# Last experts' gates by loads, their sums by features, and the first gates' exponential placed earlier

## What was changed

In the last stage the gates of group 0 are still spread by TensorE, into one bank in place of two. Those of groups 1 to 3 are turned once in f32, stored to a DRAM tensor, and loaded for each unit as a row that is broadcast to 128 partitions, into four buffers in turn, by the queue that also stores the output. `f3_down` becomes one product of 512 columns, with features as rows. At a group's end ScalarE copies the sum from its bank, TensorE turns it back in four transposes and VectorE adds it to X. The shared experts of a group are summed in the same bank as its routed ones. In the first expert layer two groups of tokens are turned, and the second half's logits made, in the loop of units; the masked keys' evictions go behind the exponential.

```diff
-LASTS = [n for n, (e, g) in enumerate(UNITS) if e >= E - 1]
+LASTS = [n for n, (e, g) in enumerate(UNITS) if e == E - 1]
+SUM3 = (6, 5, 4, 6)
...
+        gateT = prbf[0:E * (T - J), 4096:4096 + P]
+        gateB = [que2[:, 0, :], que2[:, 1, :], prbf[:, 3072:3584], prbf[:, 3584:4096]]
+        sumT = prbf[:, 4224:4224 + SEQ]
...
+            def gate_in(r):
+                g, e = divmod(r, E)
+                if r >= E + 4:
+                    sp.wait_ge(*at("f3_sx", r - 3))
+                sp.dma_start(gateB[r % 4], gated[e:e + 1, J * (g - 1):J * g, :].rearrange("a t p -> a (t p)"
+                             ).partition_broadcast(P)).then_inc(sem(f"gate{r % 4}"), 16)
+            def stored(g):
+                sp.wait_ge(*at("f3_acc", g + 1))
                 sp.dma_start(out.rearrange("b (j p) d -> p b j d", p=P)[:, g, :, :], X[:, :, :].rearrange(
                     "p (b j) d -> p b j d", b=B)[:, g, :, :]).then_inc(sem("stored"), 16)
+            sp.wait_ge(*at("f3_cte", 2))
+            sp.dma_start(gated.rearrange("e t p -> t e p"), gateT).then_inc(sem("gated"), 16)
+            sp.wait_ge(*at("gated", 16))
+            for r in range(E, E * G):
+                gate_in(r)
+                if r % E == 4:
+                    stored(r // E - 1)
+            stored(G - 1)
...
-            f0_tokens(2)
             prep_masked()
-            f0_tokens(3)
-            f0_logits(1)
...
+                    if g == 0 and e < 2:
+                        f0_tokens(2 + e)
+                    if g == 0 and e == 2:
+                        f0_logits(1)
...
 
             def f3_rows(k):
 
-                pe.wait_ge(*at("f3_cs", min(k, 1) + 1))
-                if k:
+                pe.wait_ge(*at("f3_cs", k + 1))
+                if k == 0:
+                    for t in range(J):
+                        i = pe.transpose(bb(4)[0:C3, t, :], Csp[:, t, :], identb[:, :])
+                else:
                     pe.wait_ge(*at("f3_lge", 2))
-                    pe.wait_ge(*at("f3_cte", k))
-                for n, t in enumerate((range(0, 4), range(4, 12), range(12, 16))[k]):
-                    i = pe.transpose(bb(7 if k else 4)[0:C3, n, :], Csp[:, t, :], identb[:, :])
+                    i = pe.transpose(bank[7][0:E * (T - J), 0:P], C[:, J:T, :].rearrange("p t e -> p (t e)"), ident[:, :])
                 i.then_inc(sem("f3_ct"), 1)
 
             def f3_up(n):
...
             def f3_down(n):
                 (e, g), s = UNITS[n], n % 2
                 pe.wait_ge(*at("f3_hd", n + 1))
-                if e in (0, E):
-                    wait_for(pe, "f3_acc", sum(m < n for m in LASTS))
+                if (e, g) == (E, G - 1):
+                    pe.wait_ge(*at("f3_cp", 1))
+                mm(bank[SUM3[g]][:, :], w2_l3[:, e, :], hid[:, s, :], e == E, e == E - 1).then_inc(sem("f3_dn"), 1)
+            def f3_turned(g):
+                pe.wait_ge(*at("f3_cp", g + 1))
+                pe.wait_ge(*(at("f3_acc", g) if g else at("f3_cte", 2)))
                 for j in range(J):
-                    i = mm(b4(6)[:, j, :], hid[:, s, j * P:(j + 1) * P], w2_l3[:, e, :], e in (0, E) and j == 0,
-                           e >= E - 1 and j == J - 1)
-                i.then_inc(sem("f3_dn"), 1)
+                    i = pe.transpose(b4(7)[:, j, :], sumT[:, j * P:(j + 1) * P], ident[:, :])
+                i.then_inc(sem("f3_tu"), 1)
 
             def f3_spread(r):
-                g, e = divmod(r, E)
-                pe.wait_ge(*at("f3_cte", 1 if g == 0 else 2 if g < 3 else 3))
-                if r >= 2:
-                    pe.wait_ge(*at("f3_sx", r - 1))
-                else:
-                    pe.wait_ge(*at("f3_lge", 1))
-                spread(4 + r % 2, g, e).then_inc(sem("f3_bc"), 1)
+                pe.wait_ge(*at("f3_cte", 1))
+                if r:
+                    pe.wait_ge(*at("f3_sx", r))
+                spread(4, 0, r).then_inc(sem("f3_bc"), 1)
 
             pe.wait_ge(*at("ld_w_l3", 16 * 6))
             f3_tokens(0)
...
             f3_up(1)
             f3_rows(0)
             f3_spread(0)
-            f3_spread(1)
             f3_down(0)
             for n in range(2, NU):
                 f3_up(n)
-                if n in ROUTED:
-                    r = ROUTED.index(n)
-                    if r + 2 < E * G and r != E - 2 and r != E - 1:
-                        f3_spread(r + 2)
-                if n == 10:
-                    f3_spread(E)
-                    f3_spread(E + 1)
+                if 2 <= n < E + 1:
+                    f3_spread(n - 1)
                 f3_down(n - 1)
+                if n - 2 in LASTS:
+                    f3_turned(LASTS.index(n - 2))
+                if n == 4:
+                    f3_tokens(2)
                 if n == 5:
-                    f3_tokens(2)
-                if n == 6:
                     f3_tokens(3)
                     f3_logits(1)
-                if n == 9:
+                if n == 8:
                     f3_rows(1)
-                if n == 13:
-                    f3_rows(2)
             f3_down(NU - 1)
+            f3_turned(G - 1)
 
 
         @block.scalar
...
             f0_tokens(1)
             f0_squares(3)
             prep_products()
-            f0_tokens(2)
-            prep_masked()
-            f0_tokens(3)
             f0_exp(0)
             act.activation(pad[:, :], ident[:, 0:1], ACT.Silu)
+            prep_masked()
             f0_rows(0)
 
             def f0_unit(g, e):
...
                 act.activation(lg[:, GATES[k], :], lg[:, GATES[k], :], ACT.Exp).then_inc(sem("f3_gexp"), 1)
 
             def f3_rows(k):
-                lo, hi = ((0, 4), (4, 12), (12, 16))[k]
                 act.wait_ge(*at("f3_ct", k + 1))
-                act.activation(CT[:, lo * P:hi * P], bb(7 if k else 4)[0:C3, 0:hi - lo, :].rearrange("p j n -> p (j n)"),
-                               ACT.Copy).then_inc(sem("f3_cte"), 1)
+                if k == 0:
+                    i = act.activation(CT[:, 0:J * P], bb(4)[0:C3, 0:J, :].rearrange("p j n -> p (j n)"), ACT.Copy)
+                else:
+                    i = act.activation(gateT, bank[7][0:E * (T - J), 0:P], ACT.Copy)
+                i.then_inc(sem("f3_cte"), 1)
+            def f3_copied(g):
+                act.wait_ge(*at("f3_dn", LASTS[g] + 1))
+                wait_for(act, "f3_tu", g)
+                act.activation(sumT, bank[SUM3[g]], ACT.Copy).then_inc(sem("f3_cp"), 1)
 
             def silu(n):
                 act.wait_ge(*at("f3_up", n + 1))
...
             f3_rows(0)
             for n in range(2, NU):
                 silu(n)
+                if n - 1 in LASTS:
+                    f3_copied(LASTS.index(n - 1))
+                if n == 4:
+                    f3_tokens(2)
                 if n == 5:
-                    f3_tokens(2)
-                if n == 6:
                     f3_tokens(3)
                     f3_exp(1)
-                if n == 9:
+                if n == 8:
                     f3_rows(1)
-                if n == 13:
-                    f3_rows(2)
+            f3_copied(G - 1)
 
 
         @block.vector
...
                 dve.tensor_copy(Csp[:, ts, 2 * E:3 * E], Cr[:, ts, :]).then_inc(sem(name + "_cs"), 1)
 
             f0_chosen(0)
-            f0_scaled(2)
             f0_squared(3)
             f0_second(0)
-            f0_scaled(3)
+            f0_scaled(2)
             f0_weights(0)
             split("f0", c, HALVES[0])
+            f0_scaled(3)
 
             def f0_clamped(g, e):
 
...
                 cg(dve.scalar_tensor_tensor(lg2[:, ts, :], oh[:, 0, ts, :], MASKED, lg[:, ts, :], ALU.mult, ALU.add))
                 top(cg, lg2[:, ts, :], oh[:, 1, ts, :], 3, ts)
                 cg(dve.tensor_tensor(oh[:, 0, ts, :], oh[:, 0, ts, :], oh[:, 1, ts, :], ALU.add))
-                cg(dve.tensor_tensor(C[:, ts, :], oh[:, 0, ts, :], lg[:, ts, :], ALU.mult))
-                split("f3", cg, ts)
+                if k:
+                    dve.tensor_tensor(C[:, ts, :], oh[:, 0, ts, :], lg[:, ts, :], ALU.mult).then_inc(sem("f3_cs"), 1)
+                else:
+                    cg(dve.tensor_tensor(C[:, ts, :], oh[:, 0, ts, :], lg[:, ts, :], ALU.mult))
+                    split("f3", cg, ts)
 
             def f3_hidden(n):
                 dve.wait_ge(*at("f3_silu", n + 1))
                 dve.tensor_tensor(hid[:, n % 2, :], mlpg[:, n % 2, :], bank[2 + n % 2][:, :], ALU.mult
                                   ).then_inc(sem("f3_hd"), 1)
 
-            def f3_sum(n):
-                (e, g), k = UNITS[n], LASTS.index(n)
-                dve.wait_ge(*at("f3_dn", n + 1))
+            def f3_sum(g):
+                dve.wait_ge(*at("f3_tu", g + 1))
                 dve.wait_ge(*at("f3_ln", g + 1))
-                if k:
-                    dve.wait_ge(*at("f3_acc", k))
-                dve.tensor_tensor(grp(X[:, :, :], g), b4(6), grp(X[:, :, :], g), ALU.add
+                dve.tensor_tensor(grp(X[:, :, :], g), b4(7), grp(X[:, :, :], g), ALU.add
```

(55 more changed lines are left out.)

## The program it belongs to

```python
def _L3_ffn_ref(x, gate_w, w1, w2, w3, w1s, w2s, w3s):      # 2048 tokens, 128 features, hidden 128
    scores = softmax(xt @ gate_w.T)                          # 8 experts
    top_scores, sel = top_k(scores, 2)
    routed_in = xt[token_idx] * top_scores_sorted[:, None]
    for e in range(8):
        xe = where(eid == e, routed_in, 0)
        h = silu(xe @ w1[e]) * (xe @ w3[e])
        out_routed += where(eid == e, h @ w2[e], 0)
    out = (silu(xt @ w1s) * (xt @ w3s)) @ w2s                # shared expert
    return out.at[token_idx].add(out_routed)
...
    x = x + _L3_ffn_ref(_layernorm(x), ...)
```

## Baseline

| what | before |
|---|---|
| median of 3 runs (lowest to highest) | 699.22 us (697.13 to 699.39) |
| the profiled execution's own time | 699.35 us |
| its span | 697.4 us |
| busy: TensorE, VectorE, ScalarE | 580.1 us (83%), 428.8 us (61%), 274.2 us (39%) |
| chain that ended last, by engine | TensorE 68%, VectorE 16%, ScalarE 5%, DMA 3% |
| DMA: 32.35 MB moved, mean | 46 GB/s |
| L2444, hidden product on VectorE, x36 | 24.7 us, 687 ns each |
| L1727, silu on ScalarE, x36 | 21.5 us, 597 ns each |

### Its profile

How to read it: one execution, slowest core, us unless ns; L and a number is a source line. 1 busy time by engine, 2 the same in 40 slices (tenths; PEclk the granted TensorE clock), 3 DMA queues, 4 the chain that set the end, 5 groups by cost and what they waited for, 6 DMA issues and landing times.

```text
span 697.4 us, 11107 instructions
## 1 busy us (share of the span) xinstructions
PE 580.1 (83%) x3577; PEld 395.6 (57%) x3584; DVE 428.8 (61%) x1191; ACT 274.2 (39%) x593; POOL 203.7 (29%) x204
## 2 busy tenths in 40 slices
PE   7999998778996688886999246899992879999997
PEld 5778887635554323333488135499991555555554
DVE  4869999757987726668212598035555578454443
ACT  5664455656664234430032301156660352321221
POOL 7233444400000401115525225458883011000000
PEclk9999999859999778998899575899996779999999
DMA  7574000590000000004301200300002000000000
GB/s 228 148 219 101 1 1 1 191 292 1 1 0 1 0 1 1 1 1 110 105 24 41 69 0 31 94 1 16 19 19 68 0 1 1 0 16 1 15 16 15
DMA packets 41541, 32.35 MB, mean 46 GB/s; under 512 B 4135, under 2 KB 35483, under 8 KB 41499
## 3 DMA queue, kind: packets, MB, share of 16 engines
q1 hardware_dynamic: 39451, 27.55, 13.7%
q0 software_dynamic: 2048, 4.26, 1.8%
HBM read 21.84 MB, written 9.96 MB: 46 GB/s over the span
## 4 chain that ended last, share of the span: by engine, by line
PE 68%; DVE 16%; ACT 5%; issue 4%; DMA 3%; POOL 3%; SPq 0%; DVEq 0%; ACTq 0%; POOLq 0%
PE bank L664 62%; DVE st L1760 2%; PE bank L799 2%; POOL rows L582 2%; DVE xr L1777 2%; ACT R L1393 2%; DVE R L2068 1%; DVE mv L1767 1%; DMA work<-outs 1%; ACT work L1535 1%; DMA R<-rows 1%; DMA outs<-R 1%; PE bank L782 1%; DMA R<-in_L_xattn_Wq 1%; DVE ve L1770 1%
## 5 line engine op out<-in xcount | busy, mean ns | idle before, releaser
L664 PEld LDWEIGHTS bank<-R,work 128*128 128x128 f32 (+3 forms) x768 | 89.7, 190 | 21.2 <-issue 15.3
L664 PE MATMUL bank<-m2T,work 128*128 128x128 f32 x696 | 95.8, 284 | 6.5 <-ACT accb L1596 4.6
L664 PE MATMUL bank<-R,work 128*128 128x128 f32 (+3 forms) x768 | 97.5, 287 | 3.8 <-DVE X L1859 2.3
L664 PEld LDWEIGHTS bank<-m2T,work 128*128 128x128 f32 x696 | 86.5, 196 | 14.7 <-issue 5.9
L664 PE MATMUL bank<-work,R 103*32 103x512 f32 (+1 forms) x320 | 84.5, 599 | 0.9 <-issue 0.9
L516 POOL TENSOR_TENSOR rstd<-ve,nhalf 128x4 f32<-128x4 f32 x24 | 25.2, 1065 | 161.8 <-DVE ve L1770 161.8
L1755 DVE TENSOR_SCALAR m2T<-R 128x512 f32 (+1 forms) x47 | 26.9, 575 | 64.6 <-PE bank L664 64.5
L664 PE MATMUL bank<-work,m1T 128*128 (+1 forms) x376 | 57.6, 298 | 1.5 <-ACT work L1620 1.5
L2444 DVE TENSOR_TENSOR work<-work,bank 128x512 f32<-128x512 f32 x36 | 24.7, 687 | 50.3 <-ACT work L1727 50.2
L1670 ACT ACTIVATE work<-bank,b1T 128x128 f32<-128x128 f32 x156 | 44.6, 369 | 26.7 <-PE bank L664 26.7
L1727 ACT ACTIVATE work<-bank 128x512 f32<-128x512 f32 x36 | 21.5, 597 | 83.0 <-PE bank L664 82.9
(11 more groups left out here) (353 smaller groups left out, 996.3 us busy)
## 6 DMA issues: line engine op xcount, KB each, us to landing
R<-in_L_ffn_W SPq DMA_DIRECT2D x2, 2048.0 KB, 8.6
vwd<-R SPq DMA_DIRECT2D x4, 616.0 KB
R<-vwd SPq DMA_DIRECT2D x4, 576.0 KB, 4.9
R<-rows SPq DMA_DIRECT2D x8, 264.0 KB, 3.8
work<-outs SPq DMA_DIRECT2D x8, 256.0 KB, 3.7
R<-in_L_ffn_w SPq DMA_DIRECT2D x3, 512.0 KB
rows<-R SPq DMA_DIRECT2D x1, 1056.0 KB, 7.5
outs<-R SPq DMA_DIRECT2D x1, 1024.0 KB, 10.9
```

Source lines behind the costliest of these rows:

```text
L664: return pe.matmul(o, l, r, start=start, stop=stop)
```

## On the chip

Change in run time: -1.1%.

The changed kernel took 693.67 us, the median of four runs (690.05 to 702.98), beside 698.17 us of the kernel before (696.40 to 699.39). The ratio is 0.9894, with a 95% interval from 0.9852 to 0.9936: 7.4 us less, between 4.5 and 10.3. The run of 702.98 us, over 1.5% above the fastest, is left out of the ratio. The profiled execution took 695.52 us, its span 693.8 us, so the two profiled spans differ by 3.6 us only.

What follows compares the result with a forecast made beforehand. The prediction took TensorE to bound the last stage. It netted 4 to 6 us there, plus 3.5 us less about 1 us in the first expert layer, together 8 us: 691 us, between 685 and 697.

Steps and rivals of the forecast that it cites:

- gains of 10 to 12.5, 1 and 2 us: Last stage: 24 units without spread give 10 to 12.5 us, the other 12 about 1, group 0's dropped gate split 2.
- losses of 4, 3 and 4 us: Last stage: group 0's row of steps 4 us, four turns and longer end 3, loads behind the store 2 twice.
- First expert layer, 3.5 us less 1 us: First gates: chain from first choice to exponential, 6.8 us, shortens by some 3.5 us; turns in the loop cost about 1.
- the turns moved into the loop: First expert layer: token turns moved into the loop of units cost about 1 us of the shortened chain's gain.
- the exponential's place: First gates: exponential came 6.8 us after the choice, where eight VectorE steps need 2.1 us; chain shortens by some 3.5.
- Unit of groups 1 to 3, 3.12 us to 2.6 or 2.7 us: Last stage: no spread and one down product of 512 columns shorten each unit; 24 units give back 10 to 12.5 us.
- Turns and end, 3 us: Last stage: four turns, each at most 1.00 us, and a longer end with copy and turn cost 3 us.
- The store ahead of the loads, 2 us twice: Ends of groups 1 and 2: next load waits behind the output store, which waits for the sum; 2 us lost twice.
- Group 0, 4 us less 2 us for the split: Last stage, group 0: one-bank spread in a row and both residual adds first cost 4 us; no gate split saves 2.
- Slower by loads that land only after 10.9 us: Loads issued together land late, 7 us at two group ends, 5 us at first gates: about 706 us; slower, chance 0.05.

Runs made afterwards that it cites:

- the first experiments: Kernel before with the first expert layer's part alone, 694.11 us, and changed kernel without that part, 697.24 us; both beside 700.89 us of before.

## Looking back

### Why the prediction was right in the total and wrong in its parts

The forecast was 691 us, 8 us less, from 4 to 6 us in the last stage and 2.5 us in the first expert layer; measured were 7.4 us less (4.5 to 10.3). **Two causes made it faster. The gates of the first expert layer are done sooner, and its first expert product stands 4.3 us earlier (141.96 us for 146.29 us). The last stage is 3.0 us shorter (127.9 us for 130.9 us), because loads in place of the spread take 0.51 us of TensorE's time out of each of 24 units, of which waits for loads, turns and a longer first group take most back.** Together these are 7.3 us.

That the total came out is in part luck, for two errors cancel. The forecast's own terms for the last stage are gains of 10 to 12.5, 1 and 2 us and losses of 4, 3 and 4 us; they add up to 2 to 4.5 us and not to the 4 to 6 us that it wrote. Measured were 3.0 us. In the first layer it had 2.5 us, and 4.3 us were there.

Which part is worth more in whole executions is not shown. With the first layer's part alone the kernel was 7.1 us faster (ratio 0.9899, 0.9872 to 0.9927), with the last stage's part alone 2.7 us (0.9962, 0.9934 to 0.9989). But the granted clock differed: three of the six runs of the first read 0.907, and the runs of the second 0.872 to 0.896, where before read 0.896 in nine of 17 runs. Beside runs of before at the same reading the first was 4 to 5 us faster (at 0.896) and the second 6.5 to 6.9 us (at 0.892, 0.894 and 0.896, one run each).

- **First expert layer, 3.5 us less 1 us: too small.** VectorE's last step on the first gates ended at 139.83 us in place of 143.65 us. The 1 us that the turns moved into the loop should have cost was not there: with this part alone the layer ended 4.6 us earlier. What its median has beyond that goes with a higher clock in half of its runs, and why the clock was higher there was not shown. In the changed kernel's own profile 1.6 us of the 4.3 us were gone at the layer's end, where the same work took 77.5 us for 75.7 us with this part alone, and 0.5 us was left at the last stage, behind a stretch that the change does not touch.
- **The turns are not only a cost.** The forecast credited the exponential's place with the gain and counted the turns moved into the loop as 1 us lost. With only the exponential and its VectorE work moved, and the turns left ahead of the rows, the first product came 0.9 us later, counted from the first choice: the exponential still stood 3.8 us behind the gap that it works on (4.0 us before, 0.5 us in the change), behind a copy that waited for the turn of the third group, and the last group's scaling, turn and logits stood ahead of the rows. So the turns had to move as well; an order with the last group's scaling left ahead of the gates was not tried. That kernel was 9.5 us slower in all; 6.4 us of it stand in the stretch behind the first layer that was not touched (350.6 us for 344.2 us), and why is open.
- **Unit of groups 1 to 3, 3.12 us to 2.6 or 2.7 us: right, and slightly more (2.57 us), but for another reason.** The forecast split it into 0.31 us for the spread and 0.1 us or more for one wide down product. With the gates by loads and the down products left as four of 128 columns a unit took 2.61 us, and so it did before where no spread stood between. So leaving out the spread brings 0.51 us of the 0.55 us: the product of 24 rows in bf16 between f32 ones costs its neighbours about 0.2 us besides its own 0.31 us (the down products took 1.00 us with it and 0.89 us without, the up products 1.81 and 1.71 us). Whether its type or its 24 rows does that was not tried. The wide product brings 0.04 us a unit, 1.4 us in all, and its turns (three of 0.44 us between the units) and longer end (1.4 us) cost more: with sums by tokens the last stage was 1.8 us shorter (120.6 us for 122.4 us, both with the stores later, one profile each). By these that half of the change is a loss; the two kernels' medians are too close to show it.
- **Turns and end, 3 us: right**, 1.3 us for three turns and 1.4 us for the end with the fourth.
- **The store ahead of the loads, 2 us twice: the mechanism and the pauses about right, but a term was missing.** The load waited for VectorE's addition and landed 4.16 and 4.71 us after its issue. TensorE paused 1.34 and 1.88 us; with the stores issued behind the loads the last stage was 5.5 us shorter. Most of the difference to the 3.2 us of pauses is the clock, which the forecast left out: in the 5.5 us after the second pause it was granted at 0.69, and 18 recorded passes took 9.69 us there for the 7.89 us of the 18 ahead of the pause. The Trainium skill, "TensorE: Matmul & The Clock Gate", section "What's actually happening", says that the clock is throttled by default, that activity releases it, and that it has two levels; this trace agrees after the second pause, and shows 1.00 all along after the first. The loss does not come with every such pause: with the last stage's part alone the second pause was 1.82 us and the clock stayed at 1.00.
- **Group 0, 4 us less 2 us for the split: about right, in part by luck.** From the first spread to the first unit of group 1 the change lost 1.9 us (41.72 us for 39.83 us), at a granted clock of 0.92 for 0.96. Both residual adds ahead of the second spread held TensorE for 2.07 us; with one of them put back behind the third unit that stretch, at 0.96, took 37.99 us, 1.8 us less than before, and the last stage was 3.3 us shorter. What the dropped split gave was not measured by itself.
- **Slower by loads that land only after 10.9 us: not seen.** With the stores out of their way the loads, up to four at once, landed after 3.0 to 4.0 us and kept up with a unit of 2.57 us, and no wait for them was left in the chain.

So the last stage took out about 13 us of TensorE work (24 units of 0.55 us) and kept 3 us: 5.5 us went to the loads behind the store, 2.7 us to the turns and the end, 1.9 us to group 0.

### What to carry to other kernels

When a queue both stores results and loads what is wanted next, count how long each load has between its issue and its use; a store that waits for a result belongs behind the loads that don't. A small product in another type between large ones can cost more than its own row shows, so price its removal by a period with and without it; here the kernel before already held both periods, 3.12 and 2.61 us. When one part of a change seems to be worth more than its stage shows, look at the granted clock of the runs before believing it. Moving one instruction ahead helps only when what stands before it on its engine, and what releases that, moves too: follow the chain one step back on every engine.

### What was not expected of the hardware

- The bf16 spread of 512 columns among f32 products: 0.51 us a unit, with 0.31 us from its start to the next product's start. Four f32 products of 128 columns between products of 512 took 1.00 us behind the spread and 0.89 us without it.
- The same work of some 345 us took 340.6 to 350.6 us in eight profiles, at a granted clock from 0.85 down to 0.81. Over the whole execution the kernels kept to different readings: the four runs with the exponential's place alone had 0.872 to 0.887, the twelve with the last stage's part alone, whose work up to the last stage is that of before, 0.872 to 0.896, and nine of the 17 runs of before beside the first experiments exactly 0.896. What sets it was not tried; single profiled spans that differ by under 10 us say little here, and the time of a stage says more.
- A pause of TensorE of 1.34 us left the clock at 1.00; one of 1.88 us was followed by 5.5 us at 0.69. With the residual add put back pauses of 1.66 and 2.02 us did the same; with the last stage's part alone one of 1.82 us left the clock at 1.00.
